# A two-layer attention and expert kernel: expert results scattered to rows by token and choice, plain loads for the combine, shares of three and one batches

**Profile.** How to read it: one execution, slowest core, us unless ns; L and a number is a source line. 1 busy time by engine, 2 the same in 40 slices (tenths; PEclk the granted TensorE clock), 3 DMA queues, 4 the chain that set the end, 5 groups by cost and what they waited for, 6 DMA issues and landing times.

```text
span 2124.9 us, 34523 instructions
## 1 busy us (share of the span) xinstructions
PE 1764.1 (83%) x11590; PEld 650.8 (31%) x11590; DVE 906.3 (43%) x3060; ACT 1486.4 (70%) x1735; POOL 568.7 (27%) x683
## 2 busy tenths in 40 slices
PE   4888898888988888888999996987787789968950
PEld 1222222221222122122443442232222356545620
DVE  4244434222202020111677775466474574366445
ACT  3998999999999999998454446987786144423410
POOL 2231312112100000000014233434636164272065
PEclk9999999999999999999999997999898799988985
DMA  4443444444311011010013123323241133232211
GB/s 112 160 155 117 152 157 136 154 147 132 120 31 31 24 31 27 27 31 2 0 40 119 45 71 109 106 86 101 75 158 38 40 107 111 70 109 82 80 54 52
DMA packets 145236, 180.69 MB, mean 85 GB/s; under 512 B 18971, under 2 KB 118683, under 8 KB 139163
## 3 DMA queue, kind: packets, MB, share of 16 engines
q1 hardware_dynamic: 130771, 116.93, 19.0%
q0 software_dynamic: 14240, 60.84, 8.0%
HBM read 79.27 MB, written 98.44 MB: 84 GB/s over the span
## 4 chain that ended last, share of the span: by engine, by line
PE 40%; ACT 23%; issue 14%; DVE 12%; POOL 8%; DMA 1%; SPq 0%; DVEq 0%; POOLq 0%; ACTq 0%
ACT PR L828 22%; PE PS L1022 10%; PE PS L1088 5%; PE PS L1066 5%; PE PS L1002 4%; PE PS L1036 4%; POOL PR L783 3%; PE PS L1105 3%; POOL expert_rows L771 2%; POOL WT L783 2%; PE PS L942 2%; PE PS L1153 2%; PE PS L1095 1%; POOL PR L761 1%; DVE PR L1671 1%
## 5 line engine op out<-in xcount | busy, mean ns | idle before, releaser
L828 ACT ACTIVATE PR<-PS 128x1536 f32<-128x1536 f32 (+1 forms) x972 | 1196.0, 1401 | 110.6 <-PE PS L1002 109.7
L1022 PE MATMUL PS<-PR,VG 128*32 128x512 f32 (+3 forms) x5632 | 720.5, 591 | 51.9 <-POOL PR L761 37.5
L1002 PE MATMUL PS<-QG,KG 32*128 32x512 bf16 (+4 forms) x2816 | 376.4, 377 | 124.8 <-ACT PR L828 105.2
L1002 PEld LDWEIGHTS PS<-QG,KG 32*128 32x128 bf16 (+1 forms) x2816 | 94.8, 92 | 669.9 <-ACT PR L828 542.2
L1320 DVE COPY OSB<-PS 128x512 f32<-128x512 f32 x32 | 22.1, 691 | 447.4 <-PE PS L1022 447.3
L1022 PEld LDWEIGHTS PS<-PR,VG 128*32 128x32 f32 x5632 | 118.5, 109 | 241.0 <-issue 189.8
L717 POOL MEMSET VG<- 128x1024 f32 x37 | 35.2, 951 | 514.5 <-PE PS L1022 514.5
L1066 PE MATMUL PS<-PR,MW 128*128 128x512 f32 x304 | 157.7, 602 | 14.7 <-DVE PR L1671 14.7
L895 ACT ACTIVATE PR<-PS,b 128x512 f32<-128x512 f32 x128 | 87.5, 686 | 115.5 <-PE PS L1036 115.5
L1088 PE MATMUL PS<-MW,KG 128*128 x316 | 139.7, 525 | 12.8 <-DVE KG L1656 4.1
L742 POOL TENSOR_TENSOR SQ<-QKF 128x512 bf16<-128x512 f32 (+1 forms) x22 | 29.8, 1353 | 446.4 <-issue 216.3
(11 more groups left out here) (213 smaller groups left out, 1855.6 us busy)
## 6 DMA issues: line engine op xcount, KB each, us to landing
expert_rows<-WT POOLq DMA_DIRECT2D x42, 1024.0 KB, 5.7
KG<-k_rows SPq DMA_DIRECT2D x64, 256.0 KB, 3.2
KG<-k_rows SPq DMA_DIRECT2D x32, 512.0 KB, 3.8
KG<-expert_rows SPq DMA_DIRECT2D x158, 64.0 KB
expert_rows<-KG SPq DMA_DIRECT2D x158, 64.0 KB
QG<-q_rows SPq DMA_DIRECT2D x64, 128.0 KB, 3.5
QG<-q_rows SPq DMA_DIRECT2D x32, 256.0 KB, 4.6
q_rows<-PT SPq DMA_DIRECT2D x16, 192.0 KB, 2.9
```

The lines of the kernel that those rows point to most:

```text
L828: act.activation(PR[:, at:at + n, :], PS[:, bank:bank + n, :], ACT.Exp, scale=LAYERS[a].scale).then_inc(exped, 1)
L1002: last = pe.matmul(PS[:, slot(e) + n, col:col + CHUNK - off], KG[k][r0:r0 + rows, h // L.hps, kt * P:(kt + 1) * P], QG[k][r0:r0 + rows, h ...
L1022: last = pe.matmul(PS[32 * h:32 * h + 32, ACC, off:CHUNK], VG[:, v, kt, h, :], PR[:, (TB.at[u] + h) % RINGS[a], col:col + CHUNK - off], st ...
```

**Timings so far.**

| What | us |
| --- | --- |
| time, median of 3 runs | 2121.98 (2119.25 to 2125.95) |
| profiled execution, its own time | 2126.62 |
| its span in the trace | 2124.9 |
| last attention product of the second layer | ends at 1651 |
| shared chunks 0 to 2 | 1652 to 1681 |
| expert tiles of the first share | 1702 to 1842 |
| expert tiles of the second share | 1859 to 2026 |
| shared chunks 5 to 7 | 2026 to 2049 |
| gathers and combines of chunks 4 to 7 | 2027 to 2125 |

**Task.**

```python
    # two layers; x is (4, 1024, 128); ATTN0, FFN0, ATTN1 and FFN1 are as named below
    x = x + _layernorm(ATTN0(_layernorm(x)))                 # 16 heads, full softmax
    ...
    def FFN1(x):                                             # E=16 experts, K=4 chosen, H=128, I=176
        topk_idx, topk_w = _gate(x, gate_w, gate_bias)
        combine_w = (jax.nn.one_hot(topk_idx, E, dtype=x.dtype) * topk_w[..., None]).sum(1)
        g = jnp.einsum('th,eih->tei', x, gate_proj)
        u = jnp.einsum('th,eih->tei', x, up_proj)
        act = jax.nn.silu(g) * u
        y = jnp.einsum('tei,ehi,te->th', act, down_proj, combine_w)
        sg = x @ shared_gate_w.T
        su = x @ shared_up_w.T
        return y + jax.nn.silu(sg) * su @ shared_down_w.T
    ...
```

**Modification.** An expert tile's result is no longer stored beside its input. GpSimd scatters its 128 rows to a second buffer, at row 4 x token + choice, so that a chunk's rows lie together and SyncE fetches them with one plain load of 1 MB. For this each scattered input row carries its home row as a 129th number; VectorE stages four such rows for each token in one of two buffers before the `U` steps, and copies the homes out of each loaded tile. Empty rows have homes behind the used ones, written when the buffer is cleared. The `U` steps are ordered one DMA at a time in place of four. The first share now holds three batches (111 tiles), the second one batch (47 tiles), and the shared chunks are split 4, 2, 2. The core of the diff, with comment lines that name the engine:

```diff
-SHARES = ((0, 1), (2, 3))
+SHARES = ((0, 1, 2), (3,))
-SHARED_FIRST = ((0, 3), (3, 5), (5, 8))
-XGS, YTS = 6, 4
+SHARED_FIRST = ((0, 4), (4, 6), (6, 8))
+XGS, YTS, IDS = 5, 4, 8
+WIDE = DIM + 1
+SPARE = TOKENS * CHOSEN
...
-    pool = {"S": 11 if step[1] < 2 else 22, "VG": 7, "U": 16, "A": 16}
+    pool = {"S": 11 if step[1] < 2 else 22, "VG": 7, "U": 5}
...
-                    add(("U", 1, b, n), (("I", 1, b, PARTS["I"] - 1), 6), *([(("U", 1, b, n - 1), 0)] if n else []))
+                    behind = ("U", 1, b, n - 2, CHOSEN - 1) if n >= 2 else ("U", 1, b - 1, KT + n - 2, CHOSEN - 1)
+                    add(("V", 1, b, n), (("I", 1, b, PARTS["I"] - 1), 6), *([(behind, 12)] if b or n >= 2 else []))
+                    for k in range(CHOSEN):
+                        former = ("U", 1, b, n, k - 1) if k else ("U", 1, b, n - 1, CHOSEN - 1)
+                        add(("U", 1, b, n, k), (("V", 1, b, n), 6), *([(former, 0)] if n or k else []))
...
-        XG = [KF[0][:, k * P:(k + 1) * P] for k in range(XGS)]
+        XG = [KF[0][:, k * WIDE:(k + 1) * WIDE] for k in range(XGS)]
-        YN = sb("YN", [P, CT, DIM])
+        STAGED = [sb(f"STAGED{k}", [P, CHOSEN, WIDE]) for k in range(2)]
...
+        YK = nc.dram_tensor("expert_out", [SPARE + sum(SHARE_ROWS), DIM], FP32, kind="Internal").ap()
...
 # SyncE: the load of an expert tile (T0), the store of its result (T4), the load for a combine (A)
                     if j >= XGS:
-                        sp.wait_ge(x_turned, j - XGS + 1)
+                        sp.wait_ge(id_copied, j - XGS + 1)
...
-                if kind == "T4":
-                    j, (p, n) = step[1], share(step[1])
-                    sp.wait_ge(yt_copied, j + 1)
-                    sp.dma_start(XS[p][bass.ds(rows_of.pop(j), P), :], YT[j % YTS]).then_inc(ys_out[j % YTS], 16)
+                if kind == "A":
+                    c = step[2]
+                    if c >= 2:
+                        sp.wait_ge(combined, c - 1)
+                    for k in range(YTS):
+                        sp.wait_ge(ys_out[k], 16 * len(range(k, SHARE_AT[SHARE_OF[c // 2] + 1], YTS)))
+                    rows = YK[c * CHUNK * CHOSEN:(c + 1) * CHUNK * CHOSEN, :]
+                    sp.dma_start(GA[c % 2], rows.rearrange("(t p k) m -> p t k m", t=CT, p=P)).then_inc(gathered[c], 16)
...
 # GpSimd
-            def scatter(b, n):
+            def scatter(b, n, k):
...
-                for k in range(CHOSEN):
-                    pool.indirect_dma_start(XS[p][:, :], bass.IndirectOffsetOnAxis(IDX[:, t, k:k + 1], 0), XN3[:, t, :], None)\
-                        .then_inc(scattered[b], 16)
+                if k == 0:
+                    pool.wait_ge(staged, b * KT + n + 1)
+                pool.indirect_dma_start(XS[SHARE_OF[b]][:, :], bass.IndirectOffsetOnAxis(IDX[:, b * KT + n, k:k + 1], 0),
+                                        STAGED[n % 2][:, k, :], None).then_inc(scattered[n % 2], 16)
-            def gather(c, q):
...
-                for k in range(CHOSEN):
-                    pool.indirect_dma_start(GA[c % 2][:, q, k, :], None, XS[p][:, :], bass.IndirectOffsetOnAxis(IDX[:, t, k:k + 1], 0))\
-                        .then_inc(gathered[c], 16)
...
+                if kind == "T4":
+                    j = step[1]
+                    pool.wait_ge(yt_copied, j + 1)
+                    pool.indirect_dma_start(YK[:, :], bass.IndirectOffsetOnAxis(IDT[:, j % IDS:j % IDS + 1], 0), YT[j % YTS], None)\
+                        .then_inc(ys_out[j % YTS], 16)
...
 # VectorE
+                if kind == "V":
+                    _, _, b, n = step
+                    v.wait_ge(index_set, b + 1)
+                    if b or n >= 2:
+                        v.wait_ge(scattered[n % 2], 16 * CHOSEN * ((b * KT + n) // 2))
+                    t, row = b * KT + n, STAGED[n % 2]
+                    v.tensor_copy(row[:, :, 0:DIM], XN3[:, t:t + 1, :].broadcast_to([P, CHOSEN, DIM]))
+                    v.tensor_copy(row[:, :, DIM:WIDE].bitcast(I32), w["homes"][:, t, :].unsqueeze(2)).then_inc(staged, 1)
+                if kind == "T1":
+                    j = step[1]
+                    v.wait_ge(x_turned, j + 1)
+                    if j >= IDS:
+                        v.wait_ge(ys_out[j % YTS], 16 * ((j - IDS) // YTS + 1))
+                    v.tensor_copy(IDT[:, j % IDS:j % IDS + 1], XG[j % XGS][:, DIM:WIDE].bitcast(I32)).then_inc(id_copied, 1)
```

More of the change, by code:

```diff
@@ L197, in spread_of @@
     dve = {"N": 7, "P1": 4, "P2": 4, "P3": 4, "P4": 4, "F": 5, "D": 6, "E": 4, "W": 4, "Q": 5, "R": 5, "Y2": 5, "Y3": 5,
-           "L": 2, "G": 5, "B": 4, "T": 4, "Y1": 4, "I": 8, "J": 5, "K": 3, "H": 16}
-    pool = {"S": 11 if step[1] < 2 else 22, "VG": 7, "U": 16, "A": 16}
+           "L": 2, "G": 5, "B": 4, "T": 4, "Y1": 4, "I": 8, "J": 5, "K": 3, "H": 16, "V": 5}
+    pool = {"S": 11 if step[1] < 2 else 22, "VG": 7, "U": 5}
     if kind == "Y2" and step[1] == 1 and step[3] == 0:
@@ L305, in order @@
                 add(("Y1", m, c), (("Y0", m, c), 6))
[L306 to L310, removed]
+                add(("A", 1, c), (("T4", SHARE_AT[SHARE_OF[c // 2] + 1] - 1), 24), (("Y2", 1, c - 2, 0), 24) if c >= 2 else (("Y1", 1, c), 0))
+                add(("Y2", m, c, 0), (("Y1", m, c), 8), (("A", 1, c), 24), *([(("Y2", m, c - 1, 5), 0)] if c else []))
             parts("Y2", m, c)
@@ L387, in order @@
                 t0, t1 = SHARE_AT[n:n + 2]
-                until([(("Y0", 1, c1 - 1), 0), (("K", 1, SHARES[n][-1]), 8)] + [(("U", 1, b, KT - 1), 16) for b in SHARES[n]])
+                until([(("Y0", 1, c1 - 1), 0), (("K", 1, SHARES[n][-1]), 8)] + [(("U", 1, b, KT - 1, CHOSEN - 1), 16) for b in SHARES[n]])
                 for j in range(t0, t0 + XGS):
@@ L443, in build_program @@
         KF = [t[:, :, :].rearrange("p a b -> p (a b)").bitcast(FP32) for t in KG]
-        XG = [KF[0][:, k * P:(k + 1) * P] for k in range(XGS)]
-        XTT = [KF[0][:, (XGS + k) * P:(XGS + k + 1) * P] for k in range(2)]
+        XG = [KF[0][:, k * WIDE:(k + 1) * WIDE] for k in range(XGS)]
+        XTT = [KF[0][:, XGS * WIDE + k * P:XGS * WIDE + (k + 1) * P] for k in range(2)]
         HT = [KF[1][0:HALF, 2 * k * P:2 * (k + 1) * P] for k in range(2)]
@@ L460, in build_program @@
         Y = sb("Y", [P, CT, DIM])
-        YN = sb("YN", [P, CT, DIM])
+        STAGED = [sb(f"STAGED{k}", [P, CHOSEN, WIDE]) for k in range(2)]
+        WB, YN = [t[:, :, :].rearrange("p k m -> p (k m)")[:, 0:CHUNK].rearrange("p (t m) -> p t m", t=CT) for t in STAGED]
         OT = sb("OT", [P, CHUNK])
-        WB = sb("WB", [P, CT, DIM])
         WARM = sb("WARM", [1, 1])
@@ L499, in build_program @@
         IDX = sb("IDX", [P, TILES, CHOSEN], I32)
+        IDT = sb("IDT", [P, IDS], I32)
         WK = sb("WK", [P, TILES, CHOSEN])
@@ L509, in build_program @@
             "blk4": ([P, 32], BF16), "blk8": ([P, 32], BF16), "later": ([P, E1], FP32),
-            "tri": ([P, P], FP32), "ones": ([P, P], FP32), "eids": ([P, E1], FP32), "tids": ([P, 1], FP32),
+            "tri": ([P, P], FP32), "ones": ([P, P], FP32), "eids": ([P, E1], FP32), "tids": ([P, 1], FP32), "homes": ([P, TILES, CHOSEN], I32), "blank": ([P, 2, ZERO_ROWS // P], I32),
             "wqk0": ([P, P], FP32), "wv0": ([P, 64], FP32), "wo0": ([P, P], FP32), "bo0": ([P, P], FP32),
@@ L525, in build_program @@
               for a, L in enumerate(LAYERS)]
-        XS = [nc.dram_tensor(f"expert_rows{p}", [n, DIM], FP32, kind="Internal").ap() for p, n in enumerate(SHARE_ROWS)]
+        XS = [nc.dram_tensor(f"expert_rows{p}", [n, WIDE], FP32, kind="Internal").ap() for p, n in enumerate(SHARE_ROWS)]
+        YK = nc.dram_tensor("expert_out", [SPARE + sum(SHARE_ROWS), DIM], FP32, kind="Internal").ap()
         x_in = [sem(f"x_in{c}") for c in range(CHUNKS)]
@@ L533, in build_program @@
         zeros_set, zeroed = sem("zeros_set"), sem("zeroed")
+        staged, id_copied = sem("rows_staged"), sem("homes_copied")
         prefix_set, index_set, tile_rows_set, table_set = [sem(n) for n in ("prefix_set", "index_set", "tile_rows_set", "table_set")]
-        scattered = [sem(f"scattered{b}") for b in range(BATCHES)]
+        scattered = [sem(f"scattered{k}") for k in range(2)]
         xg_in = [sem(f"xg_in{k}") for k in range(XGS)]
@@ L615, in _ @@
         def _(sp):
-            rows_of = {}
             x_v = t_in["x"].rearrange("(t p) c -> p t c", p=P)
@@ L682, in _ @@
                         sp.wait_ge(scored, len(TB.exps))
-                        for b in SHARES[p]:
-                            sp.wait_ge(scattered[b], 16 * KT * CHOSEN)
+                        for k in range(2):
+                            sp.wait_ge(scattered[k], 16 * CHOSEN * KT // 2 * (SHARES[p][-1] + 1))
                     if j >= XGS:
-                        sp.wait_ge(x_turned, j - XGS + 1)
-                    rows_of[j] = sp.value_load(TAB[0:1, p, 1, n:n + 1], min_val=0, max_val=SHARE_ROWS[p] - P)
```

(61 more changed lines are left out.)

**Estimate beforehand.** The prediction took TensorE to bound the expert tile stages and GpSimd's gathers the tail after the last tile. Its terms, 64 - 28 - 25 - 19 + 20, gave 12 us off: about 2110 us, range 2070 to 2146.

**Effect.** Run time went up by 1.6%.

The changed kernel takes 2155.51 us (2154.39 to 2157.68), against 2122.99 us for the kernel before on the same chip: a ratio of 1.0155, 95% interval 1.0140 to 1.0171. It is slower by 32.5 us.

The account below looks back on a forecast made before the run.

Parts of the forecast that it names:

- 20 off for an earlier end of attention: Attention: input scatters issued singly hold up masks less and give back 20 us, an estimate, of about 50 in waits.
- The tail, 64 off: From the last tile to the end: 99 us shrink to some 35 with plain loads, 64 us off.
- The first tile at 1740: Start of the first share: batch 2's last scatter at 1736 delays tiles from 1702, 38 us, less 10 for a shared chunk.
- little: VectorE's staging copies: about 1 us a tile, expected to take little from the 20 us gain in attention.
- The collision, 25 on: Some 20 first-share tiles: batch 3's scatters and result scatters need 66 us of GpSimd issue against 32 of TensorE; 25 us counted.
- The combines, 19 on: Expert tile stages: six combines among tiles stall TensorE, where four cost about 38 us before; 19 us more.
- The case against itself, near 2130: Attention: masks gain nothing, as GpSimd's scatter count stays and staging waits for landing; ends near 2130 us; slower had chance 0.32.

**Why the prediction was wrong.**

The prediction was 2110 us, faster; the kernel takes 2155.5, slower by 32.5. It went by a sum of 12 us off, of five terms: 64 off for a shorter tail, 28 on for a later first tile, 25 on for scatters that collide on GpSimd, 19 on for combines that stall TensorE, and 20 off for an earlier end of attention.

The main cause of the slowdown is the late scatters on GpSimd around the first share. GpSimd now issues 158 result scatters that were plain stores before, and the three-batch share makes the tiles wait for batch 2's 32 input scatters and run beside batch 3's 32. Each scatter takes 1.27 us from issue to issue. From 1750 to 1830 us a tile took 2.7 us in place of 1.6, with GpSimd issuing for 78 of 80 us. With the scatters of batches 2 and 3 left out, the changed kernel took 2109.0 us, against 2124.7 for the kernel before on the same chip; its span was 43 us below the changed kernel's, 30 of them in the first share's tiles and 14 before them. The second cause is the order of the combines: the four in a row on VectorE hold back the second share's loads, and TensorE stands 46.7 us. Ordered among the tiles instead they leave 2130.0 us, 23 less in the span. The third is VectorE before the first tile, told below. The shortened tail, 58 us back, does not pay for these.

The new shares are not the whole of it. With the old shares put back and all else as changed, the first tile came 45 us earlier (1687), but the kernel still took 2133.9, since 57 input scatters then ran beside the first 79 tiles. The kernel before with its input scatters merely ordered singly took 0.9914 of the time before, and the changed kernel with the old shares 1.0052, each against the kernel before on the same chip: at the same shares, staging, result scatters and plain loads together cost about 29 us more than they gave back.

The terms, one by one:

- **The tail, 64 off.** Right in kind: 99.6 us became 41.4, 58 off. Plain loads do what they were forecast to do; the prediction counted 35 us for two shared chunks, a load, one combine and the store, and in the trace two combines of 11 us follow each other behind a shared chunk and the load.
- **The first tile at 1740, 38 later, less 10 for the shared chunk moved ahead of it, less 20 for attention: booked as 8 later. This is the step that failed.** It came at 1732.5, 30 later. The 10 us were counted twice: a first tile at 1740 has the shared chunk already behind it, and the shorter tail was reckoned without that chunk. And of the earlier end of attention only 8 us reached the first tile. Attention did end 32 us earlier, but the wait behind it grew by 62. In the kernel before with single scatters and no staging, attention ended 34 us earlier, batch 2's first scatter came 26 us earlier, and the kernel took 2104.6 us, 18 less: the credit was real there. The changed kernel's first scatter of batch 2 came only 8 us earlier (1686.7 against 1695); its 32 scatters took 41 us, and the first tile followed 4 us behind the last. What held it, as far as the runs show, is VectorE, whose staging copies the prediction put down as "little". They take about 0.6 us a tile, but they wait for scatters to land, and VectorE works in a fixed list: batch 1's last 16 scatters came behind attention, at 1650 to 1675 us, after GpSimd had stood 22 us waiting for VectorE, and VectorE's routing of batch 2 came behind their staging. The changed kernel with the old shares has, up to this point, little but the staging beyond the kernel with single scatters, and its batch 2 scatters begin 10 us later (1679 against 1669). The other 7 us up to 1687 were not separated, and no run moved VectorE's steps alone. The two credits, 10 counted twice and 12 that did not arrive, are 22 us of the miss of 39 in the span.
- **The collision, 25 on.** Right: the first share's tiles take 220.5 us, 30 more over 1.6 us a tile than those of the kernel before (43 against 13). With the shares alone changed and results stored plainly, 111 tiles beside the same 32 input scatters took 189 us, and with result scatters but without the late input scatters 191: only both together fill GpSimd.
- **The combines, 19 on.** The size was close, 26, and the mechanism was not the one forecast. It said that six combines among tiles would stall TensorE. Instead four ran in a row before the second share: 46 us more between the shares, 20 less over 1.6 us a tile in the second. That the two sizes lie near each other is luck.
- **The case against itself, near 2130.** The prediction's strongest way to a slower kernel was that attention's masks on GpSimd, which wait behind scatters, gain nothing. They did gain, and the time went past 2130, since the wait before the first tile and the gap between the shares were not in it.

By the terms in their true sizes (30 for the first tile, 30 for the collision, 26 for the combines, 58 off for the tail) the span grows by 28, where 27.4 was measured; the forecast was 8 + 25 + 19 - 64.

Two statements of the Trainium skill stand beside this. The page "DMA: Bandwidth & Descriptors", section "Issuing engines are not separate DMA queues", says that issuing from several engines saves only the time on the sequencer that issues, which is usually small next to the DMA. Here it is not small: a scatter's 1.27 us of issue stands beside 2.3 us to landing, and it is the issue that ran out. The page "PSUM — Partial Sum Buffer", section "Engine vs sequencer instructions", says that the queues of ScalarE, VectorE and GpSimd are strictly first in, first out. The trace agrees for GpSimd: it issued its two kinds of scatters in the order of the program. SyncE, which that statement does not name, did the same here: the second share's loads stood behind the loads of combines that they did not need, and went out at 2013.6 us.

**What to carry to other kernels.**

A gain ahead of a stage counts only as far as it moves the last step that the stage waits for: here attention ended 32 us earlier and the first tile could begin only 8 us earlier than was reckoned without that gain. A small copy put into an engine's fixed list costs more than its own time when it waits for a transfer and other steps stand behind it. Before a stream of small indirect DMAs is moved to an engine, its count times the step from issue to issue belongs beside the pace of the stage it runs in, together with all else that this engine issues there: two streams that are harmless alone can fill it. In a fixed order, a load that waits for a sum holds back every load behind it; what frees nothing soon belongs behind the loads that feed the busiest engine, as the 23 us from reordering the combines show.

**What the runs showed of the hardware.**

- Rows of 516 bytes in place of 512 cost the scatters nothing that shows: 987 ns against 977 a scatter, 2.3 us against 2.2 to landing.
- A plain load of 1 MB, in pieces of four rows of 512 bytes, lands 5.7 or 6.5 us after issue (medians of the two destinations in the page after); the 16 gathers of a chunk took about 20 us of GpSimd, at 1.27 us each.
- While TensorE stood still between the shares its granted clock was 0.50 (1.2 GHz, from 1980 to 2000 us), and the first pair of a tile's gate and up products (L1095) behind the gap took 1.54 us against 0.85 in the full tile stage: this stall cost a little more than its length.
